# A recurrence of 1024 x 1024 products: state in two fp16 parts under a per-step power of two, output blocks in three groups

**Profiler page.** How to read it: one execution, slowest core, us unless ns; L and a number is a source line. 1 busy time by engine, 2 the same in 40 slices (tenths; PEclk the granted TensorE clock), 3 DMA queues, 4 the chain that set the end, 5 groups by cost and what they waited for, 6 DMA issues and landing times.

```text
span 416.3 us, 26809 instructions; the slowest of 8 cores (414.1 to 416.3 us)
## 1 busy us (share of the span) xinstructions
PE 367.1 (88%) x12074; PEld 360.2 (87%) x12074; DVE 310.4 (75%) x1216; ACT 135.6 (33%) x358; POOL 214.1 (51%) x633
## 2 busy tenths in 40 slices
PE   0000599999999999999999999999999999999996
PEld 0000499999999999999999999999999999999996
DVE  2788777777777777777777777777777777777776
ACT  1088433333333333333333222222222222222221
POOL 1069076556555656565665545445445444544542
PEclk9999999999999999999999999999999999999999
DMA  7999300000000000000000000200200200200110
GB/s 204 336 330 337 105 6 3 6 5 3 6 5 6 6 3 5 6 6 4 6 5 4 5 5 6 79 6 6 79 5 6 79 5 6 79 5 14 70 52 32
DMA packets 4435, 20.07 MB, mean 48 GB/s; under 512 B 608, under 2 KB 1248, under 8 KB 3936
## 3 DMA queue, kind: packets, MB, share of 16 engines
q1 hardware_dynamic: 4176, 18.35, 12.9%
q10 hardware_dynamic: 144, 0.00, 0.0%
HBM read 13.64 MB, written 4.72 MB: 44 GB/s over the span
## 4 chain that ended last, share of the span: by engine, by line
PE 82%; DMA 8%; DVE 5%; SPq 3%; issue 2%; ACT 0%; DVEq 0%; ACTq 0%
PE bank L504 48%; PE bank L497 34%; DMA far<-x_far 8%; DVE state L149 2%; SPq L210 1%; SPq L204 1%; DVE state L450 1%; DVE bn L373 1%; SPq L207 0%; DVE moments L365 0%; DVE lifted L431 0%; DVE total L425 0%; PE bank L486 0%; PE bank L483 0%; DVE x L439 0%
## 5 line engine op out<-in xcount | busy, mean ns | idle before, releaser
L504 PE MATMUL bank<-state,w_hi 128*128 128x72 bf16 x6016 | 329.2, 195 | 1.0
L497 PE MATMUL bank<-state,w_lo 128*128 128x48 bf16 x6016 | 292.8, 183 | 0.9 <-DVE state L149 0.7
L504 PEld LDWEIGHTS bank<-state,w_hi 128*128 128x128 f16 x6016 | 249.0, 96 | 5.0 <-DVE state L149 2.1
L497 PEld LDWEIGHTS bank<-state,w_lo 128*128 128x128 f16 x6016 | 225.8, 96 | 1.4 <-issue 1.2
L149 POOL TENSOR_TENSOR state<-state 128x48 f32<-128x48 f32 x468 | 123.2, 271 | 170.3 <-DVE state L450 120.6
L425 DVE TENSOR_REDUCE total<-bank 128x48 f32<-128x192 f32 x376 | 134.6, 358 | 79.3 <-PE bank L504 59.3
L317 ACT ACTIVATE lifted<-total,unscale 128x48 f32<-128x48 f32 x282 | 94.5, 335 | 212.0 <-DVE total L425 212.0
L149 DVE TENSOR_TENSOR state<-state 128x48 f32<-128x48 f32 x284 | 86.4, 304 | 6.6
L450 DVE TENSOR_TENSOR state<-lifted,rows 128x48 f32<-128x48 f32 x372 | 74.8, 201 | 1.0
L309 ACT ACTIVATE rows<-state 128x192 f32<-128x192 f32 x47 | 17.1, 364 | 38.9 <-DVE state L450 36.6
L243 POOL TENSOR_TENSOR w_lo<-w_raw,w_hi 128x1024 f16<-128x1024 f32 x8 | 17.0, 2128 | 22.0 <-ACT w_hi L289 22.0
(11 more groups left out here) (48 smaller groups left out, 37.8 us busy)
## 6 DMA issues: line engine op xcount, KB each, us to landing
x<-x_own SPq DMA_DIRECT2D x3, 1536.0 KB, 21.4
w_raw<-w_t SPq DMA_DIRECT2D x8, 512.0 KB, 9.7
far<-x_far SPq DMA_DIRECT2D x7, 576.0 KB, 30.3
out<-x SPq DMA_DIRECT2D x5, 768.0 KB, 4.3
far<-x_far SPq DMA_DIRECT2D x3, 192.0 KB, 19.0
out<-x SPq DMA_DIRECT2D x1, 480.0 KB, 3.0
out<-x SPq DMA_DIRECT2D x1, 192.0 KB, 2.3
out<-x SPq DMA_DIRECT2D x1, 96.0 KB, 1.6
```

The source lines that it names most:

```text
L497: pe.matmul(acc(t, o, PAIR), weights(w_lo, o, k), parts(t, k, PAIR), start=(k == 0 and o % PER == 0), stop=False, skip_group_check=True)
L504: return pe.matmul(acc(t, o, PARTS), weights(w_hi, o, k), parts(t, k, PARTS), start=False, stop=(k == K - 1 and o % PER == PER - 1), skip_ ...
```

**Timings so far.**

- measured time, median of 2 runs: 418.68 us (418.24 to 419.12)
- profiled execution: time, span of the slowest core: 418.06 us, 416.3 us
- TensorE busy: 367.1 us, 88%
- VectorE busy: 310.4 us, 75%
- ScalarE busy: 135.6 us, 33%
- GpSimd busy: 214.1 us, 51%
- granted TensorE clock: 1.0 (the slowest core)
- chain that ended last: TensorE 82%, DMA 8%, VectorE 5%
- the same, by line: L504 (`w_hi`) 48%, L497 (`w_lo`) 34%

**Computes.**

```python
x0 = _gn(x)                           # group norm of [4, 1024, 48, 48], 32 groups
Wm = W[:, :, 4, 0]                    # 1024 x 1024
def step(carry, x):
    new = relu(einsum('oc,ncw->now', Wm, carry) + b[None, :, None]) + x
    return (new, new)
xs = moveaxis(x0, 2, 0)
_, ys = scan(step, xs[0], xs[1:])             # 47 steps down
down = concatenate([xs[:1], ys])
_, ys2 = scan(step, down[-1], down[:-1], reverse=True)    # 47 steps up
return x + moveaxis(concatenate([ys2, down[-1:]]), 0, 2)
```

**Change tried.** The state is written as two fp16 parts, high and low, of the state times a power of two; the product accumulates in that scale, so bias and input row are scaled too. The power is chosen anew for each step from a bound on the norm of the state: ScalarE squares and sums the high parts, TensorE adds this over the partitions, ScalarE takes the root, GpSimd works out the bound and the factors, and VectorE cuts the bound to its exponent. The bound also needs the largest entries of the weights' Gram blocks, taken from 64 products ahead of the recurrence. The bias is written into PSUM for each step by ScalarE. The relu and the addition of the input row are one VectorE operation. The output blocks lie in groups of 3, 3 and 2, and TensorE goes through pairs of input and output groups in a new order. On the way up the kept rows are in their own scale and are brought to the current one by GpSimd, and ScalarE takes the scale off the row that is added to x. The diff, cut:

```diff
-PARTS = 3
-PAIR = 2
+PARTS = 2
 TERMS = PARTS + 1
-GROUPS = 4
-PER = K // GROUPS
-POOL_SECOND = (0, 1)
-POOL_THIRD = (0, 1, 2)
-DVE_LIFT = (3,)
+BOUNDS = (0, 3, 6, 8)
+GROUPS = len(BOUNDS) - 1
+SLOTS = 3
+ACT_HIGH = (0, 1)
 BANK = 512
-EARLY = ((0, 1), (2,))
-LATE = ((3, 4, 5), (6, 7))
+ORDER = (((0,), (0, 1)), ((1,), (0,)), ((2,), (0,)), "ready 0",
+         ((1,), (1,)), ((2,), (1,)), "ready 1", "norm",
+         ((0,), (2,)), ((1,), (2,)), ((2,), (2,)), "ready 2")
...
+        def high(t, g):
+            return parts[:, t % 2, blocks(g), 0, :]
+
+        def low(t, g):
+            return parts[:, t % 2, blocks(g), 1, :]
+
+        def moving(t, k):
+
+            return parts[:, t % 2, k, :, :].rearrange("p s e -> p (s e)")
...
+        def acc(t, o):
+            g = group_of(o)
+            return bank[t % 2][g][:, o - BOUNDS[g], 0:PARTS * COLS]
...
+            def place_scales(t):
+
+                if t > 0:
+                    pool.wait_ge(powers_ready, t)
+                if t == 0:
+                    pool.tensor_tensor(scales[:, t, :], powers[:, t, :], factors[:, :], ALU.mult).then_inc(scales_ready, 1)
+                    return
+                pool.tensor_tensor(scales[:, t, :], powers[:, t, :], factors[:, :], ALU.mult).then_inc(scale_placed, 1)
+                pool.wait_ge(scale_placed, t)
+                pool.tensor_tensor(shifts[:, t:t + 1], scales[:, t, SIGMA:SIGMA + 1], scales[:, t - 1, UNDOMAIN:UNDOMAIN + 1], ALU.mult
+                                   ).then_inc(scales_ready, 1)
...
-            def pool_parts(t):
-
-                for g in POOL_THIRD:
-                    if t > 0 and g in POOL_SECOND:
-                        pool.wait_ge(state_ready, count(t, g))
-                        less_upper(pool, t, g, 0).then_inc(part2_ready[g], 1)
-                    pool.wait_ge(part2_ready[g], t + 1)
-                    less_upper(pool, t, g, 1).then_inc(part3_ready[g], 1)
...
+            def next_bound(t):
+
+                pool.wait_ge(root_ready, t + 1)
+                pool.tensor_scalar(norms[:, t:t + 1], roots[:, t % 2:t % 2 + 1], scales[:, t, UNSIGMA:UNSIGMA + 1], bias_norm[:, :],
+                                   ALU.mult, ALU.add).then_inc(norm_known, 1)
+                pool.wait_ge(norm_known, t + 1)
+                last = t + 2
+                if last <= DOWN:
+                    more = down_add[:, :]
+                elif last == DOWN + 1:
+                    pool.tensor_tensor(turn_add[:, :], down_add[:, :], norms[:, DOWN - 1:DOWN], ALU.add).then_inc(turn_known, 1)
+                    pool.wait_ge(turn_known, 1)
+                    more = turn_add[:, :]
+                else:
+                    more = up_add[:, 2 * DOWN - last:2 * DOWN - last + 1]
+                pool.tensor_scalar(bound[:, last:last + 1], norms[:, t:t + 1], two_gain[:, :], more, ALU.mult, ALU.add).then_inc(bound_ready, 1)
...
+                pool.tensor_tensor(added[:, t % 2, :, :], centred[:, h % 2, :, :], by_channel(rstd_scaled[:, t % 2, :]), ALU.mult
+                                   ).then_inc(added_ready, 1)
...
+            def rescale(t):
+
+                h = row_of(t)
+                pool.wait_ge(state_ready, count(t - 1, GROUPS - 1))
+                back = 1.0 if h == 0 else scales[:, h - 1, UNDOMAIN:UNDOMAIN + 1]
+                pool.tensor_scalar(added[:, t % 2, :, :], rows[:, h, :, :], back, scales[:, t, DOMAIN:DOMAIN + 1], ALU.mult, ALU.mult
+                                   ).then_inc(added_ready, 1)
...
+            prepare(0)
+            for t in range(STEPS):
+                if t + 1 < STEPS:
+                    place_scales(t + 1)
+                    pool.wait_ge(scales_ready, t + 2)
+                    prepare(t + 1)
+                if t >= DOWN:
+
+                    pool.wait_ge(plain_ready, t - DOWN + 1)
+                    h = row_of(t - 1)
+                    pool.tensor_tensor(x[:, h, :, :], x[:, h, :, :], plain[:, t % 2, :, :], ALU.add).then_inc(out_ready, 1)
+                if t + 2 < STEPS:
+                    next_bound(t)
...
+            def place_bias(t):
+
+                act.wait_ge(scales_ready, t + 1)
+                if t > 1:
+                    act.wait_ge(total_ready, count(t - 2, GROUPS - 1))
+                act.activation(bias_columns(t % 2), bias_sb[:, :].rearrange("p (g b) -> p g b", g=GROUPS).unsqueeze(3).broadcast_to(
+                    [P, GROUPS, SLOTS, COLS]), ACT.Copy, scale=scales[:, t, DOMAIN:DOMAIN + 1]).then_inc(bias_placed, 1)
...
+            def square(t):
+
+                for g in range(GROUPS):
+                    act.wait_ge(high_ready[g], t + 1)
+                act.activation(squares[:, :, :], parts[:, t % 2, :, 0, :], ACT.Square, accum_out=sums[:, t % 2:t % 2 + 1]).then_inc(sum_ready, 1)
+
+            def split_high(t, g):
+
+                if g in ACT_HIGH:
+                    act.wait_ge(state_ready, count(t, g))
+                    act.activation(high(t, g), scaled_state(t, g), ACT.Copy, scale=shifts[:, t:t + 1]).then_inc(high_ready[g], 1)
+
+            def root(t):
+
+                act.wait_ge(norm_summed, t + 1)
+                act.activation(roots[:, t % 2:t % 2 + 1], norm_sum, ACT.Sqrt, bias=eps[:, :]).then_inc(root_ready, 1)
+
+            def unscale_row(s):
+
+                act.wait_ge(state_ready, count(s, GROUPS - 1))
+                if s > DOWN + 1:
+                    act.wait_ge(out_ready, s - DOWN - 1)
+                act.activation(plain[:, s % 2, :, :], scaled_row(s), ACT.Copy, scale=scales[:, s - 1, UNDOMAIN:UNDOMAIN + 1]).then_inc(plain_ready, 1)
+
             for t in range(STEPS):
-                for g in range(GROUPS):
-                    if g not in DVE_LIFT:
-
-                        act.wait_ge(total_ready, count(t, g))
-                        act.activation(lifted[:, blocks(g), :], total[:, blocks(g), :], ACT.Relu, scale=unscale[:, :]).then_inc(lifted_ready[g], 1)
-                if t + 1 < DOWN:
-                    keep_row(t + 1)
+                if t + 2 < STEPS:
+                    square(t)
+                if t + 1 < STEPS:
+                    place_bias(t + 1)
+                if t >= DOWN:
+                    unscale_row(t)
+                if t + 1 < STEPS:
+                    split_high(t + 1, 0)
+                if t + 2 < STEPS:
+                    root(t)
+                if t + 1 < STEPS:
+                    split_high(t + 1, 1)
...
+            def low_part(t, g):
+
+                dve.wait_ge(high_ready[g], t + 1)
+                factor = FIRST_SCALE if t == 0 else shifts[:, t:t + 1]
+                dve.scalar_tensor_tensor(out=low(t, g), in0=scaled_state(t, g), scalar=factor, in1=high(t, g), op0=ALU.mult, op1=ALU.subtract
+                                         ).then_inc(low_ready[g], 1)
...
+            def power(t):
+
+                dve.wait_ge(bound_ready, t)
+                dve.scalar_tensor_tensor(out=powers[:, t, :].bitcast(I32), in0=bound[:, t:t + 1].broadcast_to([P, 4]).bitcast(I32),
+                                         scalar=EXPONENT_BITS, in1=flips[:, :].bitcast(I32), op0=ALU.bitwise_and, op1=ALU.bitwise_xor
+                                         ).then_inc(powers_ready, 1)
...
             def lift(t, g):
+                if g == 0:
+                    dve.wait_ge(added_ready, t + 1)
+                dve.wait_ge(total_ready, count(t, g))
+                dve.scalar_tensor_tensor(out=scaled_state(t + 1, g), in0=total[:, blocks(g), :], scalar=0.0, in1=added[:, t % 2, blocks(g), :],
+                                         op0=ALU.max, op1=ALU.add).then_inc(state_ready, 1)
...
+            for t in range(STEPS - 1):
+                power(t + 1)
                 add_terms(t, 0)
-                for g in range(GROUPS):
-                    if g + 1 < GROUPS:
-                        add_terms(t, g + 1)
-                    add_input(t, g)
-                    if g + 1 < GROUPS:
-                        lift(t, g + 1)
-                    if t < STEPS - 1:
-                        second_part(t + 1, g)
-                        third_part(t + 1, g)
+                lift(t, 0)
+                add_terms(t, 1)
+                dve.wait_ge(scales_ready, t + 2)
+                low_part(t + 1, 0)
+                lift(t, 1)
+                add_terms(t, 2)
+                lift(t, 2)
+                high_part(t + 1, 2)
+                low_part(t + 1, 1)
+                low_part(t + 1, 2)
+            for g in range(GROUPS):
+                add_terms(STEPS - 1, g)
+                lift(STEPS - 1, g)
+                last_row(g)
...
+            for k in range(K):
+                pe.wait_ge(w_hi_ready, k + 1)
+                for o in range(K):
+                    done = pe.matmul(gram(o), weights(w_hi, o, k), weights(w_hi, o, k), start=(k == 0 and o % 4 == 0),
+                                     stop=(k == K - 1 and o % 4 == 3), skip_group_check=True)
+                    if k == K - 1:
```

(226 more changed lines are left out.)

79 lines of the change are left out of this document (37 added, 42 removed).

**Estimate beforehand.** TensorE was taken to bound the recurrence: 3.20 us of products, about 0.05 norm product, 0.3 waiting and 0.05 interference give 3.6 us a step; 94 steps make 338 us instead of 363, plus 1 us ahead: 394 us, range 383 to 406.

**Effect.** Change in run time: +1.5%.

The changed kernel takes 424.67 us (422.20 to 427.56) against 418.38 us (417.47 to 419.12): ratio 1.015, 95% interval 1.0118 to 1.0183. The forecast was 394 us, with 383 to 406 us as its range. TensorE was given 0.5 us a step less to do, and the kernel became 1.5% slower.

What follows compares the result with a forecast made beforehand.

Steps and rivals of the forecast that it cites:

- the work that goes away: TensorE's products in each recurrence step: 3.71 us falls to 3.20 us plus about 0.05 us, removing 0.5 us a step.
- the waits for data: Start of a TensorE step: second input group wanted after 0.90 us, ready at about 1.2 us, so 0.3 us waiting.
- interference: In each recurrence step: GpSimd was expected to cost some 0.05 us.
- reduction, lift, high part and low part: VectorE's last reduction about 0.31 us, then three operations at 0.2 to 0.25 us each: ready at about 1.2 us.
- the old step: Recurrence step before the change: read as 3.86 us (238.80 to 242.66), 94 of them making 363 us.
- The step that failed: Sum over the recurrence: 94 x 3.6 = 338 us instead of 363, 1 us more ahead, 24 us less.
- the forecast saving: Recurrence: 0.5 us a step removed, some returning as waits, leaving 3.6 us a step and 24 us less in all.
- the strongest way to slower: VectorE's eleven operations a step at 0.40 us need over 4.0 us, about 432 us; slower by over 2%: 0.07.

**Why the prediction was wrong.**

**The main cause: TensorE does not get its instructions fast enough once its products are shorter.** Both kernels use 128 products a step, each a weight load and a matmul. The kernel before took 3.84 us a step over them, and with its wide products the supply of instructions just kept up: it has 11 pauses for instructions, of 0.1 to 0.3 us, on all eight cores together. With all products at 25 ns the step was forecast to fall to 3.6 us, and TensorE instead runs out of instructions; the kernel took 424.7 us where 394 us was forecast. Four measurements show it:

- Instructions come in packets. The changed kernel's instruction queue carried 96 packets and 1.57 MB, 16,384 bytes each, for 24,665 TensorE instructions: about 256 a packet. The pauses lie one packet apart. The changed kernel has 260 TensorE instructions a step (128 pairs, the norm product, two waits), and 128 x 256 / 260 = 126.0 products between pauses; with one of the waits gone it has 259, and the pauses came at 126 and 127 by turns (126.5); the old kernel with narrow products has 256, and they came at 128. A wait for data comes at the same product of each step, whatever the count.
- The pauses follow the packets. In the changed kernel all 378 pauses of over 70 ns that stand at no wait for data end 2.2 to 3.0 us after an instruction packet began to move; the starts of the steps, which wait for data, lie 0.0 to 4.7 us behind one.
- With every wait for the state taken away (the products read a constant array), the kernel still took 418.3 us, 3.74 to 3.85 us a step; from pause to pause it took 3.7 to 3.9 us by the median of each core. That is how far apart the packets come, and the products between two pauses need only 3.2 us.
- With 48 instructions a step fewer (24 pairs of products made into single wide ones), the same waits for data and about the same TensorE work, the step was 3.64 us and the kernel took 401.9 us instead of 424.7 us. All but one of the pauses on each core had vanished. Of the 22.8 us, 5 us at the most are TensorE work (3.15 us a step for 3.20 us); the rest, some 18 us, goes with the 14 to 20 us of such pauses that each core of the changed kernel has.

The Trainium skill, page "Runtime: NRT & Kernel Launch", section "Instruction fetch mechanics", says that an engine's instructions are refilled in blocks of 16 KiB, 256 of them, by a DMA queue of the sequencer's own, and that the cost of crossing a block is mostly hidden. The block is as measured here; the hiding is not: pauses of 0.3 to 0.6 us at the blocks shown with the constant array, and the measurement decides.

**What was right: the work that goes away.** The prediction put the products at 3.20 us a step, and at 0.05 us the norm product (one small product a step, which adds up the squares for the bound). The trace has 25 ns a product and 0.04 us for the norm. The Trainium skill, page "TensorE: Matmul & The Clock Gate", section "Wait — 56ns, not 53.3ns?", states that matmuls never start less than about 25 ns apart; the trace agrees (48 columns 25 ns, 72 columns 33 ns).

**What was nearly right: the waits for data.** It expected 0.3 us a step of waiting for the second input group and 0.05 us of interference, in all a step of 3.60 us. With 48 instructions a step fewer, and so without the pauses, the step measured 3.64 us. The split was different. This is the timeline of the changed kernel at the start of a step that had nothing to wait for (start us, us, engine line operation, idle before and releaser):

```profile
320.40 0.35 ACT L477 ACTIVATE parts<-risen,shifts 128x72 f16<-128x72 f32 x1
...
320.85 0.29 DVE L595 SCALAR_TENSOR_TENSOR parts<-risen,shifts,parts 128x72 f16<-128x72 f32 x1
...
321.37 0.30 PEld L704 LDWEIGHTS bank<-parts,w_lo 128*128 128x128 f16 x9
...
321.59 0.31 DVE L622 TENSOR_REDUCE total<-bank 128x48 f32<-128x144 f32 x1 [0.30 <-PE bank L704]
...
321.94 0.21 DVE L629 SCALAR_TENSOR_TENSOR risen<-total,added 128x48 f32<-128x48 f32 x1
...
322.18 0.25 DVE L610 TENSOR_SCALAR parts<-risen,shifts 128x48 f16<-128x48 f32 x1
...
322.34 0.47 DVE L595 SCALAR_TENSOR_TENSOR parts<-risen,shifts,parts 128x72 f16<-128x72 f32 x2
...
322.68 0.29 PEld L704 LDWEIGHTS bank<-parts,w_lo 128*128 128x128 f16 x9 [0.33 <-DVE parts L595]
```

The step starts at 321.37, and the second group is wanted 0.9 us later but is there only after 1.3 us: reduction, lift, high part and low part of the last group, one after another, as forecast (1.2 us). The low parts took 0.29 us instead of the 0.2 to 0.25 us assumed. As a rule the start of a step waits as well, for the first group's low part, which the forecast took to be ready in time: with instructions plentiful 0.30 us a step went there and 0.12 us to the second group, 0.42 us in all for the 0.35 us forecast. Of the gap between 394 us and 401.9 us, 4 us are the longer step (94 x 0.04), although that kernel had 0.05 us a step less of products than the forecast; 2 us more come from the old step, read off as 3.86 us at one place where the mean is 3.84 us; some 2 us stay open.

**The step that failed** is the sum, 94 steps of 3.6 us. It took TensorE's own time and the waits for data as all that a step is made of, and had no term for the supply of instructions. That supply alone, with no wait for the state, holds the step at 3.74 to 3.85 us. The old profile showed an engine fed without pause at 3.84 us a step and could not show how much faster it might be fed; the limit, mostly 3.4 to 4.1 us for 256 instructions, lay around it and so inside the forecast saving. With the products alone made narrower in the old kernel, 7 us were gained of 41 us; the rest went partly to the same pauses for instructions (8 to 31 us a core) and partly to a longer wait for data (25 us on core 0, where the old kernel has 10).

**Why it ended slower, not level.** The supply alone holds the kernel at the old kernel's time: 418.3 us with no wait for the state, against 418.4 us before. The waits for data add 6.4 us to that. They do not add up in full with the pauses. Core 3, the slowest one profiled, lost 37 us to waits for data and 20 us in the pauses, against 12 us of all waits before; with the waits for data gone the pauses grew to between 44 and 56 us a core. The pauses are also irregular. The cores of the old kernel end within 2.3 us (414.1 to 416.3 us), those of the new one within 7.1 us (414.3 to 421.4 us), and the slowest counts. VectorE, which was named as the strongest way to slower, was busy 67% of the span, less than before.

**What to carry to other kernels.**

Before making many small matmuls shorter, count instructions, not only columns: here TensorE got about 256 instructions in 3.7 us, a product and its weight load every 29 ns. A product of 48 columns at 25 ns is below that, and over many such products in a row the saving came only when their number fell too (401.9 us with 24 pairs a step made into single wide products). Idle time put down to "issue" that comes 256 instructions apart, and drifts through a loop, points to this limit. Two things tell it from a wait for data: its place moves when the number of instructions changes, and it ends a steady time after an instruction packet.

**What the runs showed that was not expected.**

An instruction packet can be held up by a store. On core 3 of the changed kernel a store of 768 KB moved about 400 GB/s from 295.9 to 298.4 us. The next instruction packet began to move at 298.40 us, 6.1 us after the one before it, where 3.8 us is usual, and TensorE stood still in the middle of an output group until 300.65 us. The chain of waits there:

```profile
298.44 0.27 PE bank L704 x10
298.71 1.94 issue
300.65 0.74 PE bank L704 x22
```

Every core has one to three pauses of over 1 us, 16 in all. Ahead of 14 of them the instruction packet began to move just as the last packets of a store did; the other two, of 1.1 us, have no store ahead of them. That the store causes the 14 was read from the trace only; no run moved the stores.

The clock dropped too. Behind another such pause the granted clock had a mean of 0.70 (columns: window, length, busy us and count by engine, PEclk, DMA share, GB/s):

```profile
262.40:266.40 4.00, 3.65 (x130) 3.36 (x127) 2.78 (x13) 2.13 (x7) 2.37 (x7) 1.00 0.50 201
266.40:272.00 5.60, 3.99 (x106) 3.93 (x107) 2.21 (x10) 1.77 (x6) 2.11 (x6) 0.70 0.01 3
```

The lower level, 1.2 GHz, was granted for part of that stretch, after TensorE had stood still for 1.9 us. By an estimate this costs up to 1.7 us (5.6 x 0.30) on this core. Each core has one such fall or two behind its long pauses, and not behind each of them: after the pause at 298.71 us core 3 kept 1.00. The old kernel has none within the recurrence. That is little beside the waits and pauses, but no small part of the 6 us by which the kernel is slower. The cores' means are 0.992 to 0.996.
